# An attention block followed by a quantised feed-forward layer on one core: the first two weight tiles prepared in smaller pieces within the last batches of attention

## The chip, the core and the metric

The kernel runs on one core of a Trainium2 chip. A core has TensorE (PE, matrix products), VectorE (DVE), ScalarE (ACT) and GpSimd (POOL), which each carry out their own list of instructions in order, and SyncE (SP), which here only issues transfers. Transfers are issued from SyncE (queue q1) and ScalarE (q10) and carried out by 16 DMA engines. Engines wait for one another by semaphores. The metric is the device time of one execution in microseconds (us); a lower one is better.

## The reference

```python
# x, ctx: 16 batches x 128 x 1024, f32; the projections act on the axis of 128 rows, with 128 x 128 weights
x = x + xattn(layernorm(x), ctx, ctx, Wq, bq, Wk, bk, Wv, bv, Wo, bo)   # 8 heads of 128 columns each
#   q, k, v = W @ ... + b;  p = softmax(q k^T / sqrt(128));  result = Wo @ (p v) + bo
x = x + ffn(layernorm(x), w1, s1, w2, s2, w3, s3)
#   msb = w >> 4; lsb = ((w & 15) ^ 8) - 8     two signed 4-bit values from each packed byte
#   W = values * scale, a scale for each group of 64
#   h = silu(x @ W1^T) * (x @ W3^T);  result = h @ W2^T          1024 -> 2752 -> 1024
```

## The kernel before, in words

**Attention.** It goes batch by batch, 16 batches of about 10.7 us. For batch b TensorE computes the scores, then already the projections k, v and q of batch b+1, then the probabilities times Wo (`wo_prob`), then these times v (`attend`). VectorE takes the maxima of the scores (`maxes`), copies k and q out (`copy_k`, `copy_q`), inverts the sums of the exponentials (`invert`), takes the statistics of x two batches ahead (`stats_1`) and adds the result to x (`residual`). ScalarE computes the exponentials (`exps`), copies v and the products with Wo (`copy_v`, `copy_wop`) and normalises (`norm_1`). GpSimd scales the probabilities (`scale_prob`) and computes the normalisation's factor (`rstd_1`). SyncE loads x and ctx and stores each batch's residual, 512 KB, to memory (`keep_residual`).

**x for the feed-forward layer.** Beside the batches, batches 0 to 7 of the residual are normalised again in pairs (`norm_2`), combined (`combine_x`), split into a rounded f16 value and what is left of it (`x_high` on ScalarE, `x_low` on GpSimd, L610), and turned by DMA transposes on SyncE (`turn_x`, L417) in four parts a, b, c, d of 2, 2, 2 and 1 blocks. `NORM_AT` gives the batch at which a pair is normalised: pairs 0 to 3 at batches 2, 5, 8, 10. Pair 3 is turned last. Its blocks lie in the buffer `w13` where later tiles of weights stand: block 6 (part d) is where part `y0` of tile 0 goes.

**Weights.** The layer's first phase goes over 22 tiles of 128 hidden rows, the last one short. Each full tile is a pair of blocks, (n, 0) from w1 and (n, 1) from w3. A block is loaded into `raw`; unpacked by VectorE into the single buffer `nat` (`unpack`, four instructions, L1314); turned by a DMA transpose into `turned`, two buffers (`turn_w`, L447, which also issues the load of the block after the next); multiplied by its scales, which ScalarE's queue loads into `sc` (`load_sc`, L782), into `wf` (`scale`, L1351). A tile's seven operand blocks are sums of these (`combine_w`, L1367 to L1375) in four parts x, y0, y1 and z, each split into high and low halves by ScalarE (`w_high`, L823) and GpSimd (`w_low`, L629). The numbers after `unpack` count blocks: 0 and 1 are tile 0, 2 and 3 are (1, 0) and (1, 1), 4 and 5 are (2, 0) and (2, 1).

**Products.** A tile costs TensorE seven products of 12 matmuls (a scheme that forms the eight products of a 2 x 2 blocking by seven), called p1 to p7. VectorE adds intermediate sums (`add_t2` and others) between them. p1 needs part x of the weights; p1 of tile 0 waits besides for all parts of x to be turned. Tile 0 is woven into the end of attention: p1(0) stands between the last scores and the last `wo_prob`, then p2(0), the last `attend`, p6(0), p7(0), p5(0), and then p1(1), p6(1). p5(1) waits for t2(1), VectorE's sum. Further on the second layer (`down`) and a second half of the tokens follow in the same way; nothing of it is touched but by the change of a condition that holds for the first step alone.

The order of the work is written out by hand: each engine's program is a list, and the semaphores make the engines wait for each other. SyncE's list decides which transfer goes first.

## Time and profile before

| | before |
|---|---|
| median of 3 runs | 1465.86 us (1464.2 to 1466.08) |
| profiled execution: time, span | 1465.42 us, 1463.6 us |
| PE busy | 1428.3 us, 98% |
| PEld busy | 724.2 us, 49% |
| DVE busy | 1017.2 us, 69% |
| ACT busy | 488.3 us, 33% |
| POOL busy | 716.5 us, 49% |
| mean granted clock of TensorE | 0.990 |

The span runs from the first to the last instruction of the profiled execution; that execution's own time is 1.8 us longer. One slice of the page's picture is a fortieth of the span, 36.6 us:

```profile
PE   8999898999999999999998999999999999999999
DVE  5896568888888887555664588888888874334322
PEclk9999899999999999999999999999999999999999
```

Each digit is the busy share in tenths, in the last line the granted clock in tenths of full speed. Attention takes the first six slices, up to some 215 us; the fifth is where TensorE's share and its clock fall below 9. From there to slice 16 VectorE stands at 8.

### The profile page before, as it was taken

The numbers are of one execution on the slowest core, as the hardware profiler recorded it, in microseconds if no ns is written. First come the engines' busy times: TensorE is split into PE (matmuls) and PEld (weight loads), VectorE is DVE, ScalarE is ACT, GpSimd is POOL, SyncE is SP. The second block draws the span as 40 slices with busy tenths as digits, with TensorE's granted clock in tenths as the row PEclk, the third lists the DMA queues.
The fourth block names the chain that finished last, engine by engine and source line by source line (L and its number), as shares of the span: only waits on it lengthen the run. The fifth ranks groups of instructions, "written<-read, shape, count | busy, mean of one in ns | idle before, by whom it ended". The sixth has DMA issues, their size and how long they took to land.

```text
span 1463.6 us, 20098 instructions
## 1 busy us (share of the span) xinstructions
PE 1428.3 (98%) x7105; PEld 724.2 (49%) x7105; DVE 1017.2 (69%) x1768; ACT 488.3 (33%) x874; POOL 716.5 (49%) x633
## 2 busy tenths in 40 slices
PE   8999898999999999999998999999999999999999
PEld 7888763444444444444443444444444444444443
DVE  5896568888888887555664588888888874334322
ACT  5777543333333333222221133333333333111110
POOL 2566645555555554266563365555555552222221
PEclk9999899999999999999999999999999999999999
DMA  7488946555445444489999864444454452655853
GB/s 208 128 202 198 235 129 128 117 116 115 116 116 116 116 120 102 91 178 199 201 220 188 182 151 115 116 116 115 115 116 116 115 123 31 151 128 108 192 119 94
DMA packets 361649, 202.74 MB, mean 139 GB/s; under 512 B 299890, under 2 KB 324174, under 8 KB 361550
## 3 DMA queue, kind: packets, MB, share of 16 engines
q1 hardware_dynamic: 334798, 133.02, 41.5%
q10 hardware_dynamic: 26752, 68.44, 18.6%
q8 instruction: 57, 0.93, 0.3%
q14 instruction: 42, 0.34, 0.1%
HBM read 135.34 MB, written 17.31 MB: 104 GB/s over the span
## 4 chain that ended last, share of the span: by engine, by line
PE 79%; DVE 2%; DMA 1%; POOL 1%; ACT 1%; issue 1%; SPq 1%; DVEq 0%; ACTq 0%
PE bank L1067 17%; PE bank L1068 17%; PE bank L1069 17%; PE bank L1186 9%; PE bank L1188 9%; PE bank L1187 9%; DMA turned<-nat 1%; POOL w L629 1%; PE bank L1183 1%; PE bank L1182 1%; DVE w L1390 0%; DMA sc<-s2T 0%; SPq L417 0%; POOL w L635 0%; DVE wf L1351 0%
## 5 line engine op out<-in xcount | busy, mean ns | idle before, releaser
L629 POOL TENSOR_TENSOR w<-wf,w 128x512 f16<-128x512 f32 x302 | 397.1, 1337 | 298.9 <-ACT w L823 298.9
L1067 PE MATMUL bank<-xT,w 128*128 128x512 f16 x1208 | 458.6, 380 | 5.8 <-POOL w L629 5.8
L1068 PE MATMUL bank<-xT,w 128*128 128x512 f16 x1208 | 458.6, 380 | 0.0
L1069 PE MATMUL bank<-xT,w 128*128 128x512 f16 x1208 | 458.4, 379 | 0.0
L823 ACT ACTIVATE w<-wf 128x512 f16<-128x512 f32 (+2 forms) x174 | 158.8, 936 | 453.9 <-PE bank L1069 352.4
L1186 PE MATMUL bank<-w,hbuf 128*128 128x512 f16 x672 | 255.8, 381 | 8.3 <-POOL w L635 8.3
L1390 DVE SCALAR_TENSOR_TENSOR w<-turned,offset,sc 128x256 f32<-128x256 int16 x168 | 127.7, 844 | 184.6 <-POOL w L635 183.3
L1187 PE MATMUL bank<-w,hbuf 128*128 128x512 f16 x672 | 255.7, 381 | 0.0
L1188 PE MATMUL bank<-w,hbuf 128*128 128x512 f16 x672 | 255.7, 381 | 0.0
L635 POOL TENSOR_TENSOR w<-w 128x512 f16<-128x512 f32 x88 | 102.1, 1161 | 277.5 <-ACT w L831 277.5
L1351 DVE SCALAR_TENSOR_TENSOR wf<-turned,sc 128x512 f32<-128x512 int16 x172 | 214.3, 1286 | 20.5 <-POOL w L629 10.7
L1067 PEld LDWEIGHTS bank<-xT,w 128*128 128x128 f16 x1208 | 118.3, 98 | 155.5 <-issue 11.9
L1069 PEld LDWEIGHTS bank<-xT,w 128*128 128x128 f16 x1208 | 118.4, 98 | 143.0 <-issue 0.8
L1068 PEld LDWEIGHTS bank<-xT,w 128*128 128x128 f16 x1208 | 118.3, 98 | 137.4 <-issue 0.6
L831 ACT ACTIVATE w<-w 128x512 f16<-128x512 f32 x88 | 55.3, 629 | 350.6 <-PE bank L1188 273.4
L1314 DVE TENSOR_SCALAR nat<-raw 128x320 int16<-128x320 int16 x344 | 119.5, 410 | 20.8 <-DMA turned<-nat 20.8
L1186 PEld LDWEIGHTS bank<-w,hbuf 128*128 128x128 f16 x672 | 66.0, 98 | 90.1 <-POOL w L635 10.7
L1188 PEld LDWEIGHTS bank<-w,hbuf 128*128 128x128 f16 x672 | 66.0, 98 | 79.9 <-issue 1.1
L1187 PEld LDWEIGHTS bank<-w,hbuf 128*128 128x128 f16 x672 | 66.0, 98 | 79.1 <-issue 1.1
L640 POOL TENSOR_TENSOR hbuf<-tmp,hbuf 128x512 f16<-128x512 f32 x42 | 48.6, 1157 | 70.8 <-ACT hbuf L872 70.8
L610 POOL TENSOR_TENSOR w<-wf,w 128x512 f16<-128x512 f32 x56 | 67.1, 1223 | 3.9 <-ACT w L750 3.9
L1429 DVE SCALAR_TENSOR_TENSOR tmp<-tmp,h_scale,bank 128x512 f32<-128x512 f32 x42 | 31.4, 746 | 53.5 <-ACT bank L847 53.5
(121 smaller groups left out, 1399.8 us busy)
## 6 DMA issues: line engine op xcount, KB each, us to landing
sc<-s2T ACTq DMA_DIRECT2D x88, 256.0 KB, 5.2
raw<-in_L_ffn_w_dram SPq DMA_DIRECT2D x84, 256.0 KB, 3.3
sc<-s1T ACTq DMA_DIRECT2D x84, 256.0 KB, 4.0
sc<-s3T ACTq DMA_DIRECT2D x84, 256.0 KB, 3.9
hbuf<-in_x_dram SPq DMA_DIRECT2D x16, 512.0 KB, 5.2
hbuf<-in_ctx_dram SPq DMA_DIRECT2D x16, 512.0 KB, 5.6
x_res<-hbuf SPq DMA_DIRECT2D x16, 512.0 KB, 5.7
raw<-in_L_ffn_w_dram SPq DMA_DIRECT2D x40, 192.0 KB, 5.4
```

The source lines that it names most:

```text
L629: last = nc.gpsimd.tensor_tensor(w[:, j, 1, :], wf_part(part)[:, j], w[:, j, 0, :], ALU.subtract)
L635: nc.gpsimd.tensor_tensor(w[:, 1, :], w2f, w[:, 0, :], ALU.subtract).then_inc(s_lo["2"], 1)
L823: nc.scalar.activation(w_part(n, part)[:, :, 0, :], wf_part(part), ACT.Copy).then_inc(s_hi[part], 1)
L1067: nc.tensor.matmul(dst, w_hi, x_hi, start=start, stop=False, skip_group_check=more)
L1068: nc.tensor.matmul(dst, w_hi, x_lo, start=False, stop=False, skip_group_check=more)
L1069: return nc.tensor.matmul(dst, w_lo, x_hi, start=False, stop=stop, skip_group_check=more)
L1186: nc.tensor.matmul(dst, h[:, 0, tok], w[:, 0, :], start=i == 0, stop=False)
L1187: nc.tensor.matmul(dst, h[:, 0, tok], w[:, 1, :], start=False, stop=False)
L1188: mm = nc.tensor.matmul(dst, h[:, 1, tok], w[:, 0, :], start=False, stop=False)
L1314: last = nc.vector.tensor_scalar(nat[:, e * HALF + c0 * G:e * HALF + c1 * G], halves[:, c0:c1, 0:2 * G:2], FLIP, mask, ALU.bitwise_xor, AL ...
L1351: last = nc.vector.scalar_tensor_tensor(out=wf[:, 2 * m + e, :], in0=turned[:, g % 2, part], scalar=offset, in1=sc[:, g % 2, part], op0=AL ...
L1390: last = nc.vector.scalar_tensor_tensor(out=dst[:, r], in0=src[:, r], scalar=bits, in1=by[:, r], op0=ALU.add, op1=ALU.mult)
```

## The change

Four things move, and no instruction is added or removed.

*SyncE.* The turns of tile 0's blocks, (0, 0) and (0, 1), go ahead of the scales' stores of batch 12 and of pair 2's parts a and b in batch 13. The residual of batch 12 and the turn of (1, 0), with the raw load that goes with it, go between parts b and c of pair 3. The turn of (1, 1) goes ahead of the residual of batch 14, and the residual of batch 15 between the turns of (2, 0) and (2, 1).

*ScalarE.* In batch 10 the normalisations of pair 3 (`norm_2`) go behind the roundings of pair 2's parts c and d. The scales of tile 0 are loaded in batch 11 (before: 12). Tile 0's roundings: x stays in batch 13, y1 goes ahead of batch 14's `copy_wop`, y0 stays at batch 14's end, z goes into batch 15.

*VectorE.* `unpack` of blocks 0 and 1 goes ahead of `residual` in batches 9 and 10, of block 2 from batch 13 to 12, of block 3 from batch 15 to 14, of block 4 from the first step of the layer to the end of attention. `scale(0, 0)` goes behind `copy_q` of batch 13, `scale(0, 1)` to batch 14; `combine_w(0)` is cut in two, in batches 14 and 15; `scale(1, 0)`, `scale(1, 1)` and the first half of `combine_w(1)` go ahead of the last `residual`.

*GpSimd.* `w_low` of tile 0's x and y1 goes to batch 14, behind `scale_prob`, that of y0 and z to batch 15, behind `scale_prob`.

```diff
@@ load_tiles (SyncE)
                     turn_w((n + 2, 0))
+                    if n == 0:
+                        keep_residual(B - 1)
@@ SyncE, within the batches
                     if b == 12:
+                        turn_w((0, 0))
                         sp.wait_ge(s_sc, 8)
...
+                    if b == 13:
+                        turn_w((0, 1))
                     for pair, part in x_parts(b - 3):
                         turn_x(pair, part)
-                    if b == 12:
-                        turn_w((0, 0))
-                    if b == 14:
-                        turn_w((0, 1))
-            keep_residual(12)
-            turn_w((1, 0))
+                        if (pair, part) == (NP - 1, "b"):
+                            keep_residual(12)
+                            turn_w((1, 0))
             keep_residual(13)
+            turn_w((1, 1))
             keep_residual(14)
-            turn_w((1, 1))
-            keep_residual(15)
@@ GpSimd
-                if b == 13:
+                if b == 14:
                     w_low(0, "x")
-                if b == 14:
-                    for part in ("y1", "z", "y0"):
-                        w_low(0, part)
+                    w_low(0, "y1")
+                if b == 15:
+                    w_low(0, "y0")
+                    w_low(0, "z")
@@ ScalarE
+                if b == 14:
+                    w_high(0, "y1")
+                if b == last:
+                    w_high(0, "z")
                 copy_wop(b)
...
-                if b in NORM_AT:
-                    norm_2(2 * NORM_AT[b])
-                    norm_2(2 * NORM_AT[b] + 1)
                 for at, pair in NORM_AT.items():
...
+                if b in NORM_AT:
+                    norm_2(2 * NORM_AT[b])
+                    norm_2(2 * NORM_AT[b] + 1)
-                if b == 12:
+                if b == 11:
                     act.wait_ge(s_sT_out, 16 * 7)
                     load_sc((0, 0))
                     load_sc((0, 1))
                 if b == 13:
+                    load_sc((1, 0))
                     w_high(0, "x")
-                    load_sc((1, 0))
                 if b == 14:
-                    w_high(0, "y1")
-                    w_high(0, "z")
+                    load_sc((1, 1))
                     w_high(0, "y0")
-                    load_sc((1, 1))
@@ VectorE, step
-                unpack(place_of[(n + 2, 0)] if more else place_of[duo + 1])
-                if full and n != NT:
+                if n > 0:
+                    unpack(place_of[(n + 2, 0)] if more else place_of[duo + 1])
+                if full and n > 0 and n != NT:
                     scale(n + 1, 1)
...
-                combine_w(n + 1)
+                if n > 0:
+                    combine_w(n + 1)
@@ VectorE, batches
-                if b == 13:
-                    scale(0, 0)
+                if b == 12:
+                    unpack(2)
+                if b == 14:
                     scale(0, 1)
-                if b == 14:
-                    combine_w(0)
...
                 if b + 2 < B:
                     stats_1(b + 2)
+                else:
+                    unpack(3)
                 for hf in range(2):
                     copy_q(b + 1, hf)
+                if b in (9, 10):
+                    unpack(b - 9)
+                if b == 13:
+                    scale(0, 0)
+                if b == 14:
+                    combine_w(0, last=False)
                 residual(b)
...
             maxes(last)
+            combine_w(0, first=False)
             invert(last, 0)
             invert(last, 1)
-            unpack(3)
+            scale(1, 0)
+            scale(1, 1)
+            combine_w(1, last=False)
             residual(last)
-            scale(1, 0)
             add_t2(0)
+            combine_w(1, first=False)
+            unpack(4)
```

`combine_w` has two new arguments: `first` runs its first two operations, `last` its last two; the waits go with them.

Three places in the order of the instructions, before and after. First SyncE, from pair 3's part a on (`xT<-w` is a part of x turned, `turned<-nat` a block of weights, `raw` a block's load, `x_res` a batch's residual stored). Before:

```order
L417 DMA_TRANSPOSE xT<-w 128x16x128 [waits s_xlo_a]
L417 DMA_TRANSPOSE xT<-w 128x16x128 [waits s_xlo_b]
L417 DMA_TRANSPOSE xT<-w 128x16x128 [waits s_xlo_c]
L417 DMA_TRANSPOSE xT<-w 128x8x128 [waits s_xlo_d]
L393 DMA x_res<-hbuf 128x1024 [waits res_out0,s_res]
L447 DMA_TRANSPOSE turned<-nat 128x8x128 [waits s_w,s_unp]
L438 DMA raw<-in_L_ffn_w_dram 128x8x64 [waits s_unp]
L393 DMA x_res<-hbuf 128x1024 [waits res_out1,s_res]
L393 DMA x_res<-hbuf 128x1024 [waits res_out0,s_res]
L447 DMA_TRANSPOSE turned<-nat 128x8x128 [waits s_w,s_unp]
L438 DMA raw<-in_L_ffn_w_dram 128x8x64 [waits s_unp]
```

After:

```order
L417 DMA_TRANSPOSE xT<-w 128x16x128 [waits s_xlo_a]
L417 DMA_TRANSPOSE xT<-w 128x16x128 [waits s_xlo_b]
L393 DMA x_res<-hbuf 128x1024 [waits res_out0,s_res]
L447 DMA_TRANSPOSE turned<-nat 128x8x128 [waits s_w,s_unp]
L438 DMA raw<-in_L_ffn_w_dram 128x8x64 [waits s_unp]
L417 DMA_TRANSPOSE xT<-w 128x16x128 [waits s_xlo_c]
L417 DMA_TRANSPOSE xT<-w 128x8x128 [waits s_xlo_d]
L393 DMA x_res<-hbuf 128x1024 [waits res_out1,s_res]
L447 DMA_TRANSPOSE turned<-nat 128x8x128 [waits s_w,s_unp]
L438 DMA raw<-in_L_ffn_w_dram 128x8x64 [waits s_unp]
```

The store of batch 12's residual, the turn of (1, 0) and its raw load now stand ahead of parts c and d; the turn of (1, 1) stands ahead of the store of batch 14.

ScalarE in batch 10, from `norm_1` (L727, after: L729) to the exponentials of batch 11 (`wf<-hbuf` is `norm_2`, `w<-wf` the rounding of pair 2's parts c and d). Before:

```order
L727 ACTIVATE hbuf<-hbuf,nb,rstd 128x1024 [waits s_nb1,s_q]
L738 ACTIVATE wf<-hbuf,nb,rstd 128x1024 [waits s_xlo_b,s_xlo_a,s_nb2] x2
L750 ACTIVATE w<-wf 128x2x512 [waits x_turned_c,s_t]
L750 ACTIVATE w<-wf 128x512 [waits x_turned_d,s_t]
L715 ACTIVATE hbuf<-bank,hbuf 128x128 [waits s_rinv,s_wop,s_nmax]
```

After:

```order
L729 ACTIVATE hbuf<-hbuf,nb,rstd 128x1024 [waits s_nb1,s_q]
L752 ACTIVATE w<-wf 128x2x512 [waits x_turned_c,s_t]
L752 ACTIVATE w<-wf 128x512 [waits x_turned_d,s_t]
L740 ACTIVATE wf<-hbuf,nb,rstd 128x1024 [waits s_xlo_b,s_xlo_a,s_nb2] x2
L717 ACTIVATE hbuf<-bank,hbuf 128x128 [waits s_rinv,s_wop,s_nmax]
```

The normalisations, which wait for GpSimd's `x_low`, have gone behind both roundings.

VectorE from the last reciprocals (L1294, after: L1298) on (`nat<-raw` is `unpack`, `wf<-turned,sc` is `scale`, `wf<-wf` is `combine_w`, `tmp<-bank,tmp` is `add_t2(0)`). Before:

```order
L1294 RECIPROCAL hbuf<-hbuf 128x4 [waits s_prob,s_exp] x2
L1314 TENSOR_SCALAR nat<-raw 128x320 [waits w_turned0,raw_in1]
L1314 TENSOR_SCALAR nat<-raw 128x192
L1314 TENSOR_SCALAR nat<-raw 128x320
L1314 TENSOR_SCALAR nat<-raw 128x192
L1301 SCALAR_TENSOR_TENSOR hbuf<-bank,bo_col,hbuf 128x512 [waits s_xn,s_att] x2
L1351 SCALAR_TENSOR_TENSOR wf<-turned,sc 128x512 [waits s_lo_x,s_wz,sc_in0,w_turned0]
L1351 SCALAR_TENSOR_TENSOR wf<-turned,sc 128x512
L1402 TENSOR_TENSOR tmp<-bank,tmp 128x512 [waits s_p6,s_t1]
L1314 TENSOR_SCALAR nat<-raw 128x320 [waits w_turned1,raw_in0]
```

After:

```order
L1298 RECIPROCAL hbuf<-hbuf 128x4 [waits s_prob,s_exp] x2
L1355 SCALAR_TENSOR_TENSOR wf<-turned,sc 128x512 [waits s_lo_x,s_wz,sc_in0,w_turned0]
L1355 SCALAR_TENSOR_TENSOR wf<-turned,sc 128x512
L1355 SCALAR_TENSOR_TENSOR wf<-turned,sc 128x512 [waits s_lo_y0,s_lo_y1,sc_in1,w_turned1]
L1355 SCALAR_TENSOR_TENSOR wf<-turned,sc 128x512
L1373 TENSOR_TENSOR wf<-wf 128x512 [waits s_lo_z,s_w]
L1374 TENSOR_TENSOR wf<-wf 128x512
L1305 SCALAR_TENSOR_TENSOR hbuf<-bank,bo_col,hbuf 128x512 [waits s_xn,s_att] x2
L1409 TENSOR_TENSOR tmp<-bank,tmp 128x512 [waits s_p6,s_t1]
L1380 TENSOR_TENSOR wf<-wf 128x512 [waits s_wy]
L1382 TENSOR_TENSOR wf<-wf 128x512 [waits s_s2]
L1318 TENSOR_SCALAR nat<-raw 128x320 [waits w_turned1,raw_in0]
```

Both scalings of tile 1 and half of its combination stand ahead of the last residual; the unpacking of block 3 has gone up, out of this piece, and that of block 4 follows at its end.

## Rows read from the trace of the kernel before

**Rows 1.** TensorE's timeline: start us, us, engine, line, operation, tiles, count, [idle before <-releaser].

```profile
111.07 1.95 PE L1045 MATMUL bank<-hbuf 128*128 128x128 f32 x16
...
114.70 1.95 PE L1036 MATMUL bank<-hbuf 128*128 128x128 f32 x16
146.49 3.76 PE L1045 MATMUL bank<-hbuf 128*128 128x128 f32 x16 [3.13 <-ACT hbuf L705]
...
152.92 1.95 PE L1036 MATMUL bank<-hbuf 128*128 128x128 f32 x16
...
177.64 3.78 PE L1045 MATMUL bank<-hbuf 128*128 128x128 f32 x16 [6.77 <-POOL hbuf L592]
...
183.87 1.95 PE L1036 MATMUL bank<-hbuf 128*128 128x128 f32 x16
...
196.86 0.38 PE L1067 MATMUL bank<-xT,w 128*128 128x512 f16 x1
...
201.53 2.16 PE L1045 MATMUL bank<-hbuf 128*128 128x128 f32 x16 [1.92 <-POOL hbuf L592]
...
207.90 0.38 PE L1067 MATMUL bank<-xT,w 128*128 128x512 f16 x1
...
223.96 0.61 PE L1067 MATMUL bank<-xT,w 128*128 128x512 f16 x1 [5.54 <-POOL w L629]
...
238.61 0.38 PE L1067 MATMUL bank<-xT,w 128*128 128x512 f16 x1
```

**Rows 2.** Windows: stretch, length, busy of five engines (count), granted clock, DMA share, GB/s.

```profile
146.00:148.00 2.00, 1.51 (x7) 1.54 (x8) 1.96 (x4) 0.93 (x2) 1.04 (x1) 0.50 1.23 259
200.00:205.00 5.00, 3.46 (x23) 2.64 (x24) 1.30 (x5) 1.47 (x3) 2.48 (x3) 1.00 0.42 85
223.96:227.60 3.64, 3.64 (x9) 1.30 (x10) 3.59 (x6) 0.00 (x0) 3.64 (x3) 0.53 0.97 208
```

**Rows 3.** ScalarE's timeline, batch 10: normalisations, then two roundings of x.

```profile
139.16 2.37 ACT L738 ACTIVATE wf<-hbuf,nb,rstd 128x1024 f32<-128x1024 f32 x2 [2.95 <-POOL w L610]
141.44 1.56 ACT L750 ACTIVATE w<-wf 128x1024 f16<-128x1024 f32 x2
```

**Rows 4.** GpSimd's timeline, batches 11 to 13.

```profile
152.62 1.27 POOL L599 TENSOR_TENSOR wf<-wf 128x512 f32<-128x512 f32 x1
...
157.75 2.04 POOL L592 TENSOR_TENSOR hbuf<-hbuf 128x512 f32<-128x512 f32 x2
...
164.31 4.50 POOL L610 TENSOR_TENSOR w<-wf,w 128x512 f16<-128x512 f32 x4
```

**Rows 5.** VectorE's timeline, batch 13 and the first steps of the FFN.

```profile
171.66 1.29 DVE L1351 SCALAR_TENSOR_TENSOR wf<-turned,sc 128x512 f32<-128x512 int16 x2 [5.35 <-DMA sc<-s1T]
...
224.01 1.40 DVE L1314 TENSOR_SCALAR nat<-raw 128x320 int16<-128x320 int16 x4 [0.84 <-DMA turned<-nat]
...
235.39 0.75 DVE L1429 SCALAR_TENSOR_TENSOR tmp<-tmp,h_scale,bank 128x512 f32<-128x512 f32 x1 [2.35 <-ACT bank L847]
...
237.74 0.69 DVE L1402 TENSOR_TENSOR tmp<-bank,tmp 128x512 f32<-128x512 f32 x1
```

**Rows 6.** SyncE's timeline; the last row is from the chain of waits.

```profile
137.61 0.38 SPq L393 DMA_DIRECT2D x_res<-hbuf  x1
138.03 7.32 SPq L417 DMA_TRANSPOSE xT<-w  x1
145.39 2.22 SPq L417 DMA_TRANSPOSE xT<-w  x1
...
163.26 7.15 SPq L417 DMA_TRANSPOSE xT<-w  x1
...
789.27 5.57 SPq L417
```

**Rows 7.** The tile `turned`, 130 to 260 us: its transposes and their landing.

```profile
L447 SPq DMA_TRANSPOSE turned<-nat x10: 1246/1332/6147, 128.5 to 252.4; - x10
...
DMA to landing us min/median/max: 3.1/3.3/9.9
```

More of the change, by code:

```diff
@@ L1353, in scale, with combine_w @@
                 last.then_inc(s_w, 1)
-            def combine_w(n):
+            def combine_w(n, first=True, last=True):
                 k = whole(n)
-                dve.wait_ge(s_w, scaled((n, 0)))
                 if is_end(n):
+                    dve.wait_ge(s_w, scaled((n, 0)))
                     for part in ("y0", "y1"):
@@ L1363, in combine_w @@
                     nc.vector.tensor_scalar(wf[:, 3, :], wf[:, 0, :], -1.0, None, ALU.mult).then_inc(s_wy, 1)
-                else:
+                    return
+                if first:
+                    dve.wait_ge(s_w, scaled((n, 0)))
                     dve.wait_ge(s_w, scaled((n, 1)))
@@ L1371, in combine_w @@
                             dve.wait_ge(out_done[u], 32)
+                if last:
                     dve.wait_ge(s_wy, n + 1)
@@ L1595, in _ @@
                     powers(b - 5)
-                if b == 9:
-                    unpack(0)
-                if b == 10:
-                    unpack(1)
-                if b == 13:
-                    unpack(2)
             maxes(last)
+            combine_w(0, first=False)
             invert(last, 0)
             invert(last, 1)
-            unpack(3)
+            scale(1, 0)
+            scale(1, 1)
+            combine_w(1, last=False)
             residual(last)
-            scale(1, 0)
             add_t2(0)
+            combine_w(1, first=False)
+            unpack(4)
             for half in range(2):
```

## The prediction

> **What bounds the kernel now.** The page comes first: TensorE is busy for 1428.3 of 1463.6 us, so only its idle time and its slow clock can be won. The change touches nothing but the end of attention and the first weight tiles, so next I read TensorE's timeline between 105 and 240 us [rows 1]. A batch without a wait goes from line 1045 (the probabilities times Wo) to the next batch's scores in 114.70 - 111.07 = 3.63 us. Four places are worse. In batch 11 line 1045 starts after 3.13 us idle, and the scores follow after 6.43 us, 2.8 too many. In batch 13 it is 6.77 us idle, and 6.23 to the scores, 2.6 too many. Between the first product and line 1045 of batch 15 it is 1.92 us. Before the second product of tile 1, at 223.96, it is 5.54 us. The 2.8 and 2.6 are the clock: from 146 to 148 it is granted at 0.50 of 2.4 GHz (1.2 GHz), and so it is again from 223.96 to 227.60, which costs half of that, 1.8 us; after the 1.92 us it stays at 1.00 [rows 2]. Together 17.4 us idle and 7.2 us of slow clock: 24.6 us are the ceiling.
>
> **Who is late.** In batch 11 it is ScalarE. Its two normalisations (line 738) wait 2.95 us for POOL, and behind them stand two roundings of x that were ready, 1.56 us [rows 3]. In batch 13 VectorE is held at line 1351, 5.35 us for the DMA of tile 0's scales, and then by its second block; the reciprocals that free the probabilities stand behind both [rows 5]. For tile 1, scaling and combining stand after the last residual and add_t2(0), and POOL's rounding after them.
>
> **The change, place by place** (times on the clock of the profile before).
>
> *Batch 11.* The two roundings now run inside the 2.95 us wait, which takes 1.56 off; and unpack(0), 1.4 us [rows 5], no longer stands ahead of batch 10's maxima, so that POOL, which ends the wait, may be up to 1.2 earlier. That is 1.6 to 2.8 of the 3.13; I take 2.6. With 0.5 us idle the clock should hold, as it did over 1.92. Gain 2.6 + 2.8 = 5.4, at least 1.6.
>
> *Batch 12.* A new wait. POOL combines x in four passes from 152.62 and only then, at 157.75, scales the probabilities, 1.02 for a half [rows 4]. Moved up with ScalarE by 2.7 it gets there at 155.0, and the first half is ready at 156.1. TensorE, at 160.0 before, could start at 154.6. Idle 1.5, below the 1.92 that cost no clock. Kept: 3.9. unpack(2) stands ahead of this batch's reciprocals now, but they are ready before POOL is.
>
> *Batch 13.* The scales are asked for in batch 11, some 20 us before their use, and scale(0,0) follows copy_q, so it holds nobody. 6.77 and 2.6 go. POOL's rounding of x, which ended at 164.31 + 4.50 = 168.8 [rows 4], ends 2.5 earlier, at 166.3; half the probabilities are ready at 167.4, TensorE at 167.1. The scores of batch 14 start at 167.4 + 3.63 = 171.1, not 183.87. From them to the first product it was 12.99 us [rows 1], in which scale(0,1) and unpack(3), 1.3 and 1.4, have TensorE's seven us of projections as cover: the first product could start at 184.1.
>
> *Here the price begins.* The first product waits for all four parts of x to be turned; and w_high(0, "y0") waits for part d on ScalarE, ahead of batch 15's exponentials. SyncE now has keep_residual(12), turn_w((1, 0)) and a raw load between parts b and c. A transpose does not get off SyncE at once behind plain transfers. One stood 0.4 us behind a residual store and took 7.32, the equal one after it 2.22; another took 7.15 with the scales' loads about; one right behind a raw load took 5.57 [rows 6]. So a blocked one is released 138.03 + 7.32 - 2.22 - 137.61 = 5.5 us after a store of 512 KB was issued, and some 3.4 (5.57 - 2.22) after a raw load. The store of batch 11 goes at about 161 (a little later than before, as the weight block (0, 1) is now ahead of pair 2; part a followed at 163.26 then). Part a then leaves at 168.5 and b at 170.7; the store of batch 12 goes at 170.8, the weight block leaves at 177.6 (5.5 blocked, 1.3 itself [rows 7]), the raw load at 178.2, c at 183.8, d at 185.2. Landing of such a block was 3.1 to 9.9 after its issue, 3.3 in the middle [rows 7], mostly 2 after it has left: part d is in at about 187, with bounds of 182 (nothing blocked) and 193 (7.3 for both). So the first product starts at 187, not 184.1: 2.9 us idle. Gain kept there: 196.86 - 187 = 9.9.
>
> The Trainium skill (Advanced Engine Details and Errata, X-Bar Transpose) says that transposing DMAs are as fast as plain ones, at 350 to 400 GB/s. By that page no transpose would be blocked, the first product would not wait, and the time would be that of the first rival below. The 7.32 against 2.22 us of equal transposes [rows 6] speaks against it.
>
> *Batch 15 to the product p6(0).* 207.90 - 196.86 = 11.04 before [rows 1]. POOL had its roundings of w ahead of the probabilities; now y0 and z come behind them, and the chain is exponentials, probabilities, copies, z: about 10. So p6(0) at 197.0, gain 10.9.
>
> *Tile 1.* scale(1,0), scale(1,1) and the first half of combine_w(1) run within batch 15's end, so that tile 1's z is rounded about when TensorE asks for it, four products of (223.96 - 5.54 - 207.90) / 4 = 2.63 after p6(0)'s start. The 5.54 and 1.8 go. Late next is the single file through `nat`: unpack(4) ends 3.6 us after p6(0) does (sum, combining, unpacking); then turn, unpack(5), turn, unpack(6), at 3.3 for a turn and 1.4 for an unpacking, with keep_residual(15) moved between the turns, which blocks the second by 0 to 2.5. unpack(6) starts 15.6 to 18.1 - 1.4 = 14.2 to 16.7 after p6(0)'s start, and the sum t2(1), for which p5(1) waits, is ready 12.0 later, as from 224.01 to 238.4 before, less 2.35 idle [rows 5]. So p5(1) starts at 223.2 to 225.7; I take 224.6. TensorE alone would be at 197.0 + 9 x 2.63 = 220.7. Against 238.61 [rows 1] that is 14.0 gained. Beyond it VectorE, busy 8 tenths in this phase by the page, catches up, and all later work moves up unchanged.
>
> *The clock.* Idle 2.9 and 3.9 us (in two pieces, before p2(1) and p5(1)). 3.13 cost 2.8 and 5.54 cost 1.8, 1.92 nothing: so 0 to 4.6 here. I take 1.5, as both lie nearer to 1.92 in one piece.
>
> **Sum.** 14.0 - 1.5 = 12.5. From the profiled execution's 1465.42 (span 1463.6 and 1.8 around it) that leaves 1452.9; the median of the runs, 1465.86, stands 0.4 higher, so I say 1453.
>
> **The rivals.**
> *Transposes come freely.* Part d lands before 184.1 and only the file through `nat` is left: 2.9 more, no clock lost there; gain 16 to 17.5, 1449. For it: a weight block takes SyncE 1.33 in the middle [rows 7]. Against it: [rows 6].
> *The queue is worse.* Part d lands at 193 to 196 and the clock is slow after it: 6 to 9 less and 1 more off, gain 4 to 7, 1459.5. For it: two of these four rows are over 7 us, in just this stretch.
> *Slower: x's last parts become the end of attention.* The place is part d again, behind the weight block, which waits for scale(0,0) and so for POOL's rounding of x. Each us past 187 costs one at the first product; from 199.5 on the kernel is slower. With 7.3 for each of five issues from 161 on and a landing of 9.9 it is 207.4, 20 later: 1473. Against it: never were more than two in a row blocked.
> *It does not do what it says.* The four unpackings (1.4) and two scalings (1.3) stand ahead of residuals and reciprocals; if each holds TensorE, 8.2 go, and with a landing 4 us late nothing is left: 1465. Against it: POOL, not VectorE, is last in batches 12 and 13 as worked out above.
>
> **How the numbers follow.** The forecast has 0.52 (1450.5 to 1456), free transposes 0.2, the worse queue 0.17, no effect 0.04, slower 0.07. A measurement of this kernel tells about 0.2%, 2.9 us, from no change. The range 1447.5 to 1460.5 takes in the free queue and most of the worse one. Faster 0.88, same 0.04, slower 0.08 (some of the worse queue's tail).
>
> **What would show it.** After: under 1 us idle before batch 11's products with Wo and a clock of 1.00 there, 1 to 2 before batch 12's, none to speak of before batch 13's; tile 0's scaling without a wait for its scales; SyncE's turn of (1, 0) taking over 4 us and part c over 3; the first product waiting for a turn of x; p2(1) or p5(1) waiting for VectorE. I am wrong if part d lands before the last scores end, if batch 13 still waits, or if tile 2 keeps TensorE waiting beyond p5(1).

## The result and the profile after

| | before | after |
|---|---|---|
| timed with each other: median | 1466.01 us (1464.2 to 1473.22, 10 runs) | 1460.46 us (1457.85 to 1466.03, 10 runs) |
| ratio after / before | | 0.9965, 95% interval 0.9952 to 0.9979 |
| profiled execution: time, span | 1465.42, 1463.6 us | 1458.06, 1456.2 us |
| PE / DVE / POOL busy | 1428.3 / 1017.2 / 716.5 us | 1423.8 / 1022.9 / 719.2 us |
| mean granted clock | 0.990 | 0.996 |

The change makes the kernel faster, by 0.35% (0.21 to 0.48%, 3.1 to 7.0 us). The forecast was 12.5 us. The sign was right and the size was not: less than half came.

The same places in TensorE's timeline of the changed kernel as in [rows 1] (line 1049 is the former 1045, 1040 the former 1036, 1071 the former 1067; the columns are as there):

```profile
143.43 2.02 PE L1049 MATMUL bank<-hbuf 128*128 128x128 f32 x16 [0.58 <-ACT hbuf L707]
147.14 1.95 PE L1040 MATMUL bank<-hbuf 128*128 128x128 f32 x16
156.88 2.02 PE L1049 MATMUL bank<-hbuf 128*128 128x128 f32 x16 [2.51 <-ACT hbuf L707]
...
171.26 2.59 PE L1049 MATMUL bank<-hbuf 128*128 128x128 f32 x16 [3.33 <-ACT hbuf L707]
176.67 1.50 PE L1040 MATMUL bank<-hbuf 128*128 128x128 f32 x12
...
189.16 0.38 PE L1071 MATMUL bank<-xT,w 128*128 128x512 f16 x1
...
192.64 1.16 PE L1049 MATMUL bank<-hbuf 128*128 128x128 f32 x8 [0.72 <-POOL hbuf L593]
...
211.33 0.39 PE L1071 MATMUL bank<-xT,w 128*128 128x512 f16 x1 [0.87 <-POOL w L630]
215.22 0.39 PE L1071 MATMUL bank<-xT,w 128*128 128x512 f16 x1 [1.12 <-DVE tmp L1417]
225.65 0.39 PE L1071 MATMUL bank<-xT,w 128*128 128x512 f16 x1 [2.49 <-ACT tmp L841]
229.38 0.38 PE L1071 MATMUL bank<-xT,w 128*128 128x512 f16 x1 [0.96 <-DVE tmp L1409]
```

Batch 11's 3.13 us are 0.58, and the scores of batch 12 come at 147.14 instead of 152.92. Batch 12 has a new wait, 2.51. Batch 13 still waits, 3.33 instead of 6.77, and is still slow behind it: 5.4 us to the scores at 176.67. The first product starts at 189.16 without a wait. Of tile 1's 5.54 us 0.87 are left where they were, at 211.33; 1.12 stand ahead of the product at 215.22 (p3(0)), 2.49 and 0.96 ahead of p2(1) and p5(1).

ScalarE's timeline tells who is late in batches 12 and 13. It is neither of the engines that the forecast named:

```profile
150.57 1.06 ACT L752 ACTIVATE w<-wf 128x1024 f16<-128x1024 f32 x1 [3.15 <-DMA xT<-w]
150.59 1.16 ACTq L784 DMA_DIRECT2D sc<-s1T  x2
151.78 1.36 ACTq L784 DMA_DIRECT2D sc<-s3T  x2
153.27 0.37 ACT L717 ACTIVATE hbuf<-bank,hbuf 128x128 f32<-128x128 f32 x1 [1.64 <-issue]
...
165.69 1.58 ACT L752 ACTIVATE w<-wf 128x1024 f16<-128x1024 f32 x2 [4.82 <-DMA xT<-w]
167.17 0.35 ACT L717 ACTIVATE hbuf<-bank,hbuf 128x128 f32<-128x128 f32 x1
```

Line 752 rounds pair 3's x into the buffer `w`, from which SyncE turns pair 2. It waits 3.15 us for part a of pair 2 to have left that buffer, and 4.82 us for part c; the exponentials of batches 12 and 13 (line 717) stand behind it, and behind these the copy of v (line 707), for which TensorE waits. In batch 12 the four loads of the scales stand there too: until they are issued, from 150.59 to 153.1, ScalarE starts nothing, 1.64 us more. In the five traces of the kernel before line 750, the same instruction, waits for no transfer here. SyncE's single issues of the changed kernel (start, time until the next can go) show why the parts are late:

```profile
136.78 3.96 SPq L447 DMA_TRANSPOSE turned<-nat  x1
140.78 1.38 SPq L438 DMA_DIRECT2D raw<-in_L_ffn_w_dram  x1
142.20 6.22 SPq L417 DMA_TRANSPOSE xT<-w  x1
148.47 1.99 SPq L417 DMA_TRANSPOSE xT<-w  x1
...
152.07 0.44 SPq L393 DMA_DIRECT2D x_res<-hbuf  x1
152.55 9.55 SPq L417 DMA_TRANSPOSE xT<-w  x1
162.15 1.31 SPq L417 DMA_TRANSPOSE xT<-w  x1
...
165.74 5.60 SPq L417 DMA_TRANSPOSE xT<-w  x1
171.38 2.98 SPq L417 DMA_TRANSPOSE xT<-w  x1
...
175.09 1.56 SPq L447 DMA_TRANSPOSE turned<-nat  x1
...
177.86 5.76 SPq L417 DMA_TRANSPOSE xT<-w  x1
183.67 1.31 SPq L417 DMA_TRANSPOSE xT<-w  x1
```

Block (0, 1) with its raw load now goes ahead of pair 2, so part a is issued at 142.20, 4.2 us later than the 138.03 of [rows 6]. Part c takes 9.55 us, against 3.87 in the profile of before; the scales of tile 0, which ScalarE's queue now asks for at 150.59 to 153.1, are in flight at that time. In the last four rows, which the forecast had worked out one by one, the end is as forecast, d gone at 185.0 for 185.2, and the way to it is not: see the section on the prediction.

### The profile page after: what moved, and what is told of

It reads as the page before. It is cut to its first block, busy times and chain, and to the rows that moved or that the text cites. A ratio compares the mean times of both kernels' runs of the same rounds, so it can differ in the third digit from the quotient of the medians.

```text
span 1456.2 us, 20098 instructions
## 1 busy us (share of the span) xinstructions
PE 1423.8 (98%) x7105; PEld 719.6 (49%) x7105; DVE 1022.9 (70%) x1768; ACT 488.6 (34%) x874; POOL 719.2 (49%) x633
## 4 chain that ended last, share of the span: by engine, by line
PE 77%; DVE 3%; DMA 2%; issue 1%; POOL 1%; SPq 0%; ACT 0%; DVEq 0%; ACTq 0%
PE bank L1071 17%; PE bank L1073 17%; PE bank L1072 17%; PE bank L1190 8%; PE bank L1192 8%; PE bank L1191 8%; DMA turned<-nat 2%; DVE w L1397 1%; PE bank L1187 1%; PE bank L1186 1%; DMA sc<-s2T 0%; SPq L417 0%; DVE wf L1355 0%; DVE nat L1318 0%; POOL w L636 0%
## 5 line engine op out<-in xcount | busy, mean ns | idle before, releaser
L1355 DVE SCALAR_TENSOR_TENSOR wf<-turned,sc 128x512 f32<-128x512 int16 x172 | 214.9, 1289 | 14.0 <-POOL w L630 12.7
L1071 PEld LDWEIGHTS bank<-xT,w 128*128 128x128 f16 x1208 | 118.1, 98 | 156.5 <-issue 12.5
```

Source lines behind the costliest of these rows:

```text
L1071: nc.tensor.matmul(dst, w_hi, x_hi, start=start, stop=False, skip_group_check=more)
L1355: last = nc.vector.scalar_tensor_tensor(out=wf[:, 2 * m + e, :], in0=turned[:, g % 2, part], scalar=offset, in1=sc[:, g % 2, part], op0=AL ...
```

## The experiments

All runs stand beside the kernel before on the same chip. "Scores(14)" is the start of batch 14's scores. A table at the end of the section has the places of all traces.

**Is the trace typical?** The changed kernel once more.

> The changed kernel once more, without an edit, as the base for the three beside it and as a second trace of it. If the delays found in its first trace are its order's own, they come again: 2 to 3 us idle before batch 12's products with Wo and 3 to 4 before batch 13's, both released by ScalarE's copy of v, and ScalarE waiting 3 and 5 us for turned parts of x; the first product not waiting for x. Then its gain at p5(1) is again 9 to 10 us. If they were chance, one of these waits is away or more than 2 us different. The stretch from 750 to 840 us, where 1.9 us of the gain were lost in the first trace, is either again 2 us longer than in the kernel before (order) or not (chance).

Ratio 0.9954 (0.994 to 0.9968). ScalarE waits for the same two parts again, 2.10 and 4.25 us. In this execution batch 12 waits 1.44 us for GpSimd, as forecast, batch 13 waits 2.73, the last of it for GpSimd, which scales what ScalarE computed late, and keeps its clock; and a delay shows that the first trace did not have. VectorE and TensorE:

```profile
184.00 1.40 DVE L1318 TENSOR_SCALAR nat<-raw 128x320 int16<-128x320 int16 x4 [4.07 <-DMA turned<-nat]
185.32 1.28 DVE L1278 SCALAR_TENSOR_TENSOR hbuf<-bank,hbuf 128x512 f32<-128x512 f32 x2
```

```profile
186.06 2.05 PE L1040 MATMUL bank<-hbuf 128*128 128x128 f32 x16 [1.32 <-DVE hbuf L1278]
189.78 0.38 PE L1071 MATMUL bank<-xT,w 128*128 128x512 f16 x1 [1.67 <-DMA xT<-w]
```

unpack(3) needs `nat`, out of which (1, 0) is being turned, and `copy_q` (line 1278) stands behind it. (1, 0) left SyncE at 175.55 and was in only at 184.0. So batch 15's scores wait 1.32 us; the first product then waits 1.67 for part d.

**Are the scales' early loads what delays part c?** They are put back by a batch, alone and together with the block of the next question.

```diff
-                if b == 11:      # load_sc((0, 0)), load_sc((0, 1))
+                if b == 12:
```

> The changed kernel with tile 0's scales loaded in batch 12, as before the change. Theory A (the four early scale loads on ScalarE's queue are what holds back the turn of x part c, 9.55 us on SyncE): part c is issued in 4 to 5 us, ScalarE's wait of 4.82 us for it falls under 1, batch 13's idle of 3.33 goes below 1 with the slow clock, the last scores come 3 to 5 us earlier; the first product may then wait 1 to 3 us for part d. Total 2 to 4 us faster than the changed kernel. Rival B (part c is held by the 1.5 MB of x, ctx and residual ahead of it): part c keeps 8 to 9.5 us and nothing changes, within 1 us. Rival C (the scales come late again for scale(0, 0), as before the change): VectorE waits for their DMA and it is 2 to 5 us slower.

> Both edits, scales in batch 12 and block (0, 1) behind part d. If the two delays are independent and are the whole of what was missing in attention, batches 12 and 13 have under 2 us idle each, the clock stays at 1.00 there, the last scores come at 182 to 184 (187.4 in the changed kernel), and the first product then waits for x's part d: 4 to 6 us faster than the changed kernel at the first product at most, 3 to 5 at the end. If the turn queue only passes the delay on (rival), part d is late by as much and the total is within 1 us of the changed kernel.

Part c in the first kernel, and in the second the part that goes when the scales are loaded now (part a of pair 3):

```profile
153.03 5.92 SPq L417 DMA_TRANSPOSE xT<-w  x1
```

```profile
160.85 10.75 SPq L417 DMA_TRANSPOSE xT<-w  x1
```

With the scales asked for in batch 11, part c took 8.50 to 9.67 us in the seven traces of changed orders; with the scales in batch 12 it took 5.92 and 5.69. So the other queue's loads cost the transpose some 3 us. But they are not saved by a later place: they fall on pair 3 then, which takes 8.16 (part b) and 10.75 (part a), and the first product comes at 195.73 and 191.49. The ratios are 0.9998 (0.9978 to 1.0018) and 0.9967 (0.9952 to 0.9981). Moving the scales alone gives the whole gain back: (1, 0) is turned later, and `copy_q` holds batch 15's scores for 4.95 us. Batch 13 still waits 2.33 us in it and loses its clock, though ScalarE's wait for part c is down to 0.91. What stands ahead of its exponentials now is the issuing of the loads:

```profile
162.25 1.16 ACTq L784 DMA_DIRECT2D sc<-s1T  x2
163.44 2.49 ACTq L784 DMA_DIRECT2D sc<-s3T  x2
166.05 0.37 ACT L717 ACTIVATE hbuf<-bank,hbuf 128x128 f32<-128x128 f32 x1 [3.19 <-issue]
```

**Is block (0, 1) ahead of pair 2 the other half?** It is turned behind pair 2's part d, and unpack(2) follows behind batch 13's `copy_q`.

```diff
-                    if b == 13:
-                        turn_w((0, 1))
                     for pair, part in x_parts(b - 3):
                         turn_x(pair, part)
+                        if (pair, part) == (2, "d"):
+                            turn_w((0, 1))
```

> The changed kernel with the turn of block (0, 1) behind pair 2's part d, as before the change, and unpack(2), which has to follow it, in batch 13 behind copy_q. Theory A2 (that turn with its raw load ahead of pair 2's part a made part a late): part a leaves SyncE some 3 to 5 us earlier, ScalarE's wait of 3.15 us in batch 11 goes, batch 12's idle of 2.51 falls to 1.5 (what GpSimd leaves) and everything behind moves up, 1 to 3 us at the last scores. Rival: part a is bound by the residual store ahead of it and not by the weight block, then its issue ends within 1 us of where it did and ScalarE's wait stays.

ScalarE's two waits for turned x shrink to 0.29 and 0.84 + 1.37 us, batch 13 waits 0.25:

```profile
148.16 1.06 ACT L752 ACTIVATE w<-wf 128x1024 f16<-128x1024 f32 x1 [0.29 <-DMA xT<-w]
...
161.03 1.06 ACT L752 ACTIVATE w<-wf 128x1024 f16<-128x1024 f32 x1 [0.84 <-DMA xT<-w]
163.46 0.63 ACT L752 ACTIVATE w<-wf 128x512 f16<-128x512 f32 x1 [1.37 <-DMA xT<-w]
```

```profile
167.60 2.02 PE L1049 MATMUL bank<-hbuf 128*128 128x128 f32 x16 [0.25 <-ACT hbuf L707]
...
187.93 0.38 PE L1071 MATMUL bank<-xT,w 128*128 128x512 f16 x1 [1.66 <-DMA xT<-w]
```

Scores(14) start at 171.31, where the forecast had 171.1. The edit moves unpack(2) too, but VectorE is not what TensorE or ScalarE waited for in batches 12 and 13 of the changed kernel. So what failed in batch 13 is this: pair 2's turned parts hold ScalarE. Of the 5.4 us gained there against the first trace of the changed kernel 1.2 are left at the first product, which now waits for part d: the ratio is 0.9955 (0.9938 to 0.9972), that of the changed kernel.

**The parts of the change alone.** The kernel before with only ScalarE's normalisations moved behind its roundings (first) or only the scales asked for in batch 11 (second).

```diff
-                if b in NORM_AT:     # ahead of the roundings of x ...
-                    norm_2(2 * NORM_AT[b]); norm_2(2 * NORM_AT[b] + 1)
+                # ... now behind them
```

> The kernel before with one edit: in batch 10 pair 3's normalisations go behind the roundings of pair 2's parts c and d. Theory: batch 11's 3.13 us idle falls to about 1 to 1.6 and its 2.8 us of slow clock go, so the scores of batch 12 start 4 to 5 us earlier; GpSimd's combining then gives a new wait of 1 to 2.5 in batch 12; the waits of batch 13 and tile 1 stay as they are. 2.5 to 4.5 us faster in all. Rival (the gain is passed on to batch 13, where the scales' DMA sets the time by itself): the scores of batch 14 start where they did and it is within 1 us.

> The kernel before with one edit: tile 0's scales are loaded in batch 11 and not in 12. Theory A (scale loads hold back the turns of x): VectorE's 5.35 us wait for the scales goes, but the turn of pair 2's part c on SyncE takes longer than its 3.87 and ScalarE waits 2 to 5 us for it, so that of the 6.77 + 2.6 us of batch 13 only 3 to 6 are won. Rival (no cost of the scale loads, as the prediction had it): all 9 go. Rival 2: scale(0, 1), ahead of the reciprocals, then waits for its turned block or for GpSimd's rounding of x, and the gain is under 2 us.

The swap brings batch 11 from 3.13 to 1.67 us idle and keeps its clock: scores(12) at 148.90, 3.1 us ahead of the mean of the five traces of before (table below). At scores(14) 1.6 of these are left and at the first `down` product 1.0, since batch 13 waits 5.88 us for GpSimd, and that for VectorE, which stands 5.87 us before the scales' landing. The ratio is 0.9994 (0.9978 to 1.001). The early scales take that wait away, and another stands in its place. VectorE, then GpSimd, then SyncE's part d of pair 2 in this kernel:

```profile
173.04 2.49 DVE L1351 SCALAR_TENSOR_TENSOR wf<-turned,sc 128x512 f32<-128x512 int16 x4 [6.68 <-POOL w L610]
```

```profile
169.52 3.38 POOL L610 TENSOR_TENSOR w<-wf,w 128x512 f16<-128x512 f32 x3 [3.51 <-ACT w L750]
```

```profile
156.25 8.26 SPq L417 DMA_TRANSPOSE xT<-w  x1
```

Part d takes 8.26 us beside the scales' loads (1.31 before), and part c, gone after 3.86, lands 16.0 us after its issue; ScalarE's roundings wait 4.63 and 1.31 us for them, GpSimd's is late as well, and scale(0,0) waits for GpSimd. The ratio is 0.998 (0.9961 to 0.9998); this profile is of the slowest of the kernel's twelve runs, 1470.62 us for a median of 1465.01. So neither part is worth much alone, 0.4% at most; the whole change, with both and the rest, gave some 5 us. The two without the rest were not run.

**The delay of `copy_q`.** unpack(3) goes behind batch 14's residual (second kernel); the first turns besides (0, 1) behind pair 2, with unpack(2) in batch 13, and (1, 0) behind all of pair 3, behind the residual of batch 12.

```diff
                 if b == 12:
                     unpack(2)
...
-                else:
-                    unpack(3)
...
+                if b == 14:
+                    unpack(3)
```

> The changed kernel with the turn of block (0, 1) behind pair 2's part d (as in e3), the residual of batch 12 and the turn of (1, 0) behind pair 3's part d as before the change, and unpack(3), which follows that turn, behind batch 14's residual. Theory (part d, held behind the weight block and its raw load, ends attention): part d leaves SyncE at 177 to 179, the first product does not wait for x and starts at 184 to 186 (187.9 in e3), copy_q of batch 15 does not wait for the turn of (1, 0); tile 1's second scaling may come 1 to 3 us later. 1 to 4 us faster than e3 up to the first product of tile 2. Rival (the gain is passed on to tile 1, whose blocks are turned later by as much): the first product is earlier but the product p5(1) is not, and the total is within 1 us of e3.

> The changed kernel with unpack(3) behind batch 14's residual and no longer ahead of copy_q of batch 15. Theory: the last scores, which waited 1.32 us for copy_q in the second trace of the changed kernel, do not wait; but the first product waits for part d all the same and starts at 189 to 190: no change, within 1 us of the changed kernel. Rival: it is the copy that counts and the kernel gets 1 to 3 us faster.

The first has no wait at its first product (188.34), but unpack(3) waits for (1, 0), the reciprocals of batch 15 stand behind it, and TensorE waits in batch 15:

```profile
198.94 1.44 PE L1048 MATMUL bank<-hbuf 128*128 128x128 f32 x5 [7.84 <-POOL hbuf L592]
```

Its ratio is 0.9959 (0.9933 to 0.9984); the profiled run, 1468.06 us, is 4.3 above its median. The second has the first product at 188.19 without a wait and a ratio of 0.9932 (0.9907 to 0.9956), the best of all; its interval overlaps that of the changed kernel, so that it is better is not shown. Batch 13 waits 2.84 us in it and loses its clock.

**Do both remedies add up?** (0, 1) late and unpack(3) late.

> Block (0, 1) turned behind pair 2's parts, and unpack(3) behind batch 14's residual; the rest as changed. If the two delays left in the changed kernel (turned parts of pair 2 late for ScalarE, copy_q behind unpack(3)) are each real and add up: scores(14) at 171 to 173.5, the projections of batch 15 without a wait for VectorE, first product at 186.5 to 187.5, and 1 to 3 us under the changed kernel, a ratio of 0.992 to 0.994. If the turns are merely moved (part d, late by what the blocks save elsewhere, holds the first product with xT as releaser for 1.5 to 3 us): first product at 188 to 189.5 and the ratio of the changed kernel, 0.995 to 0.9965.

They do not. Scores(14) are at 171.60, batch 15's projections wait 0.76 us for VectorE's residual and its scores for nobody, but:

```profile
188.67 0.38 PE L1071 MATMUL bank<-xT,w 128*128 128x512 f16 x1 [3.41 <-DMA xT<-w]
```

The ratio is 0.9945 (0.9925 to 0.9965). Whatever TensorE gains in batches 13 to 15, part d of pair 3 is the end of it: it left SyncE between 183.9 and 187.0 in every trace in which (1, 0) goes ahead of part c, but for the 193.3 of the kernel with only the scales moved.

**What varies by itself.** The kernel before and the changed one, one profile each time.

> The kernel before once more, for a second trace. Between the first product of the second layer (601 us) and the first product of the second half (839 us) it took 238.3 us in its first trace, 238.4 in e5 and 242.6 in e6, both with the order of before in that stretch; 240.1 to 242.8 in the five traces with the changed order. If that stretch varies by chance, this trace can lie anywhere from 238 to 243; if the changed order lengthens it, it is 238.2 to 238.6.

> A third trace of the kernel before, for the same question: by chance anywhere from 238 to 243 us for the stretch from the second layer's first product to the second half's; by order 238.2 to 238.6 again.

> The kernel before, once more. The stretch from tile 0's first down product to the first product of the second half was 238.3, 239.6 and 237.8 us in its three traces. If the changed order really costs there, it is 237.5 to 239.7 again; if the stretch varies by execution, values of 240 to 243 turn up for the kernel before too.

> The changed kernel, once more. That stretch was 240.2 and 241.2 us in its two traces. If the changed order really costs there, it is 240 to 242.5; if it varies by execution, a value under 239.5 turns up. The first down product at 591.5 to 594 in either case.

> The kernel before, as in e12: 237.5 to 239.7 in that stretch if the changed order costs there, some 240 to 243 if it varies by execution. Batch 13 waits 4.5 to 5.6 us for GpSimd, not the 6.77 of its first trace.

With the first traces that makes five of before and three of after. Times in us, "middle" from tile 0's first product of the second layer (`down`) to the first product of the second half:

| kernel | scores(12) | wait, batch 13 | scores(14) | first product | first `down` | middle | span |
|---|---|---|---|---|---|---|---|
| before | 152.92 | 6.77 | 183.87 | 196.86 | 601.21 | 238.28 | 1463.6 |
| before (e9) | 151.90 | 4.78 | 180.17 | 193.16 | 599.70 | 239.64 | 1463.5 |
| before (e10) | 151.57 | 5.39 | 180.28 | 193.28 | 599.44 | 237.76 | 1461.3 |
| before (e12) | 151.94 | 6.04 | 181.97 | 194.96 | 601.62 | 239.86 | 1465.6 |
| before (e14) | 151.52 | 4.33 | 180.67 | 193.65 | 598.11 | 237.69 | 1459.9 |
| after | 147.14 | 3.33 | 176.67 | 189.16 | 591.97 | 240.15 | 1456.2 |
| after (e1) | 147.53 | 2.73 | 173.86 | 189.78 | 593.46 | 241.15 | 1458.7 |
| after (e13) | 147.76 | 3.14 | 176.95 | 189.44 | 593.42 | 237.77 | 1455.3 |
| scales in batch 12 (e2) | 147.58 | 2.33 | 174.95 | 195.73 | 599.73 | 240.12 | 1464.1 |
| (0, 1) late (e3) | 147.59 | 0.25 | 171.31 | 187.93 | 591.56 | 241.56 | 1457.2 |
| both (e4) | 147.22 | none | 170.46 | 191.49 | 595.20 | 242.76 | 1462.1 |
| swap only (e5) | 148.90 | 5.88 | 179.80 | 192.78 | 599.00 | 238.38 | 1461.5 |
| scales in 11 only (e6) | 152.59 | 5.88 | 182.55 | 195.54 | 602.16 | 242.56 | 1468.8 |
| part d first (e7) | 147.66 | 3.13 | 175.84 | 188.34 | 599.21 | 242.90 | 1466.2 |
| unpack(3) late (e8) | 147.81 | 2.84 | 175.70 | 188.19 | 592.15 | 240.60 | 1456.9 |
| both late (e11) | 147.17 | 0.98 | 171.60 | 188.67 | 592.81 | 242.40 | 1459.3 |

Batch 13's wait varies by 2.4 us between executions of the kernel before, and the trace on which the forecast rests has the longest of the five. From p5(1) to the first `down` product it is 362.6 us in all 16 traces, and from the second half's first product to the end 624.1 in these eight. The middle varies, in 237.7 to 239.9 for before and 237.8 to 241.2 for after. The two neighbours with the former order, e5 and e6, took 238.4 and 242.6; with the changed order eight of nine traces took over 240, with the former one of seven. Nothing in the middle itself was changed. So the changed kernels may well lose a microsecond there by the times at which they reach it, but these traces don't show that it is no chance.

## Why the prediction was wrong

The forecast was 1453 us and a gain of 12.5; measured are 1460.46 and 5.5 (3.1 to 7.0). That is what the forecast gave to "the queue is worse" (gain 4 to 7, 1459.5), but not by that rival's way: part d did not land at 193. (The 4 to 7 are counted from the 14.0 at p5(1); from the 12.5 it would be 2.5 to 5.5.) By the means of the rows above (five and three traces) the first product came 194.4 - 189.5 = 4.9 us earlier, forecast 9.9; from there to the first `down` 405.6 - 403.5 = 2.1 were won, forecast 14.0 - 1.5 - 9.9 = 2.6; the middle gave 1.0 back, forecast 0. Together 6.0, the difference of the mean spans (1462.8 and 1456.7). Step by step:

- *Batch 11, 5.4 us.* Right: 5.8, 0.58 us idle and the clock at 1.00. A part of it was luck of the first trace, whose scores(12) were 0.9 later than the mean of five: the slow clock took 6.43 us for what took 5.08 to 5.29 in the other four. By the means 4.5 were won.
- *Batch 12, 1.5 us idle for GpSimd.* Right in one trace of three (1.44, e1); in the others ScalarE is last and it is 2.5 and 2.4. ScalarE's 3.15 and 2.96 us for part a of pair 2 were not in the forecast, nor the time in which it issues the scales' loads.
- *Batch 13, "6.77 and 2.6 go".* **This is the step that failed.** 3.33, 2.73 and 3.14 us of wait are left, and in two of three traces the clock fell behind it; scores(14) are at 173.9 to 177.0 and not at 171.1. The forecast priced the transposes that stand behind (1, 0) and asked only who waits for pair 3. It did not price what (0, 1) ahead of pair 2 and the scales' loads beside it do to pair 2, whose buffer ScalarE needs back before it can go on to the exponentials: ScalarE waited 4.82, 4.25 and 4.64 us for part c, and with (0, 1) behind pair 2 TensorE's wait is 0.25 (0.98 in e11). [Rows 6] had the numbers: 7.32 with a plain transfer just ahead, 7.15 with the scales' loads about. They were used for one place only.
- *The size of the wait.* 6.77 was the worst of five; the mean is 5.5. With the 0.9 by which scores(12) were late, most of the 2.5 us is explained by which that trace's first product stands behind its mean, and which the forecast counted as gain. So of the 5.0 us missing at the first product half is the changed kernel (189.5 instead of 187; e3, without batch 13's wait, wins back 1.5 of these) and half the trace that was read.
- *Part d and the first product, 187.* The time was right by luck. Part c of pair 3 took 5.76, put at 5.6, and d was gone at 185.0, put at 185.2. But the store of batch 12 went at 174.47, put at 170.8, and the turn of (1, 0) right behind it held SyncE for 1.56 us (1.64 and 2.03 in the other two traces), put at 6.8: the forecast had priced it by rows of parts of x twice its size. One miss is 3.7 us too late, the other 5.2 too early, and they nearly cancel. The sign that SyncE's turn of (1, 0) would take over 4 us did not come. e3 and e11, where nothing else holds TensorE, show the first product waiting for `xT` at 187.93 and 188.67, e1 at 189.78. The forecast said that it would wait for a turn of x; in two of three traces of the changed kernel it doesn't, as TensorE is later than part d.
- *unpack(3) has cover.* Wrong in e1, e2 and e4: `copy_q` behind it held the scores for 1.3, 4.95 and 2.3 us (0.6 in e3). It costs nothing only when (1, 0) has landed by then.
- *Tile 1.* The 5.54 us are gone from their place but for 0.87, and came up again in others: between the starts of p6(0) and p5(1) TensorE idles for 5.45, 4.49 and 5.09 us, against 5.54 to 5.69 before; 3.9 were forecast. That stretch takes 29.5, 30.1 and 30.6 us, put at 27.6, and 31.0 before in the mean. The file through `nat` is next, as forecast: unpack(6) starts 16.7 us after p6(0), the upper end of 14.2 to 16.7. p5(1) comes at 229.4 instead of 224.6; 2.2 of these 4.8 us are brought along, 1.9 are in this stretch, and 0.7 before p6(0).
- *The clock, 1.5 lost.* It was, in two of three traces: behind 2.5 us idle ahead of p2(1) it is granted at 1.00 in the first, at 0.60 and 0.61 in the others, which costs each 1.5 us. It was lost in batch 13 besides. And that 1.92 us idle ahead of batch 15 cost nothing was chance of the trace that was read: behind the same 1.93 us three of the other four traces of before lost the clock, and p6(0) starts 12.6 to 12.7 us after the first product and not 11.0. None of the three of the changed kernel lost it there; so this stretch gave 1.2 us in the mean, forecast 1.0.
- *All later work moves up unchanged.* Right up to the first `down`: the 7.1 us won at p5(1) in the mean are 7.1 there. Behind it, it is not shown either way; the middle takes 238.6 before and 239.7 after in the mean, with ranges that overlap.

Of the rivals, *transposes come freely* falls: part c of pair 3, for which it counts, held SyncE for 5.76, 7.57 and 5.02 us in the three traces, and part d landed at 186.9 to 189.6. The Trainium skill (Advanced Engine Details and Errata, X-Bar Transpose) has transposing DMAs as fast as plain ones. For the time at SyncE this case differs from it, 9.55 us for part c against 0.44 for the plain store of 512 KB just ahead of it, and the measurement decides. *Slower: x's last parts* had the right place and the wrong price. *No effect* was nearer than its 0.04 said: e2, e5 and e6 show three neighbours of this order that bring little or nothing (ratios of 0.9998, 0.9994 and 0.998).

What stays open: why a transpose waits at SyncE beside plain transfers. That ScalarE's loads lengthen it is shown by an edit (e2 and e4); for SyncE's own transfers only the durations in different places speak. Open too is whether the changed order costs a microsecond in the middle.

## What to carry to other kernels

When a transfer is put earlier, price everything that stands behind it, and also who needs back the buffers that those later transfers read: here a turn moved past four others, and loads moved beside them, gave the buffers of the x parts back 3 and 8 us late (part a in at 150.5 instead of 147.4, part c at 165.6 instead of 157.4), and the engine that waited for them carried the exponentials. A wait that one transfer ends is worth what the next one leaves: two parts of this change that each remove a clear wait of the profile gave 0.4% at most, or nothing, alone. Where the wait to be removed hangs on the queue, read several executions first, since the one at hand may be the worst; and one trace does not tell what an idle time costs in clock either.

## What the hardware showed

- **Transposes and plain transfers.** Turned parts of x of the same size (a, b and c), in all 16 traces up to the first product: issued over 5 us behind SyncE's last plain transfer they hold SyncE for 1.8 to 2.0 us, 1.9 to 2.3 us behind one for 3.6 to 4.0, 2.4 to 3.0 us behind one, with the scales' loads just asked for, for 7.0 to 7.5, and right behind one (within 0.2 us) for 5.0 to 10.75. Behind another transpose it is 1.8 to 3.2 us in most cases; the longest, 3.4 to 8.2, are nearly all part b of pair 3 in kernels that ask for tile 0's scales in batch 12. In the kernel with part d first nothing of SyncE stood between parts b and c of pair 3, but scales were asked for on ScalarE's queue at 175.54, and the part issued at 175.10 took 4.50 us. Weight blocks, half the size, held SyncE for only 1.5 to 4.6 us right behind a store, but landed 4.2 to 11.2 us after their issue.
- **The clock over short idle times.** The length of one idle time did not decide. The same 1.9 us ahead of batch 15 (kernel before, first trace and e9) and the same 2.5 us ahead of p2(1) (changed kernel, first trace and e1), with the columns of [rows 2]:

```profile
201.53:207.90 6.37, 6.37 (x44) 4.99 (x45) 0.69 (x1) 1.19 (x2) 0.95 (x1) 1.00 0.41 85
197.84:205.86 8.02, 8.02 (x44) 5.97 (x45) 0.69 (x1) 1.19 (x2) 0.94 (x1) 0.79 0.32 67
225.65:229.38 3.73, 2.77 (x13) 1.12 (x13) 3.33 (x6) 2.92 (x5) 1.49 (x2) 1.00 0.43 85
226.57:230.86 4.29, 4.29 (x13) 1.58 (x14) 3.78 (x7) 2.99 (x4) 2.05 (x2) 0.60 0.51 105
```

  The clock stayed at 1.00 of 2.4 GHz behind 2.73 (e1, batch 13) and even 3.58 us (e2, at 807 us), and fell to 0.50 for some 3 us (1.2 GHz) behind 1.93. Behind the 3.33 us of batch 13 in the changed kernel:

```profile
171.26:176.67 5.41, 5.41 (x33) 5.38 (x33) 4.34 (x10) 2.60 (x4) 1.68 (x3) 0.68 1.15 248
```

- **VectorE beside GpSimd.** Scaling two pieces (line 1355) takes 1.28 us when GpSimd is idle (at 213.28); while GpSimd works, from 191.54 to 204.1, they take 2.27 and 3.03, and the additions of two operands in the same memory 1.5 instead of 0.7 each. Line 1305, which reads one of its operands from a bank, keeps its 0.70 each at 202.98:

```profile
192.31 2.27 DVE L1355 SCALAR_TENSOR_TENSOR wf<-turned,sc 128x512 f32<-128x512 int16 x2
195.79 3.03 DVE L1355 SCALAR_TENSOR_TENSOR wf<-turned,sc 128x512 f32<-128x512 int16 x2 [1.21 <-POOL w L630]
199.97 1.53 DVE L1373 TENSOR_TENSOR wf<-wf 128x512 f32<-128x512 f32 x1 [1.15 <-POOL w L630]
...
202.98 1.40 DVE L1305 SCALAR_TENSOR_TENSOR hbuf<-bank,bo_col,hbuf 128x512 f32<-128x512 f32 x2
```

  The Trainium skill (GPSIMD Engine Reference, Specifications) says that GpSimd's interfaces to that memory are shared with VectorE, with contention when VectorE's instruction has two operands there; the trace agrees. These stand ahead of unpack(4), which ends 7.7 us after the start of p6(0), put at 6.2, so they are a part of the 1.9 us that tile 1 took longer than forecast; how much was not tested.
